# Spectral side work moved into slots inside each layer product, the back transforms split over two phases, and a second PSUM bank for the last spectrum

**Profiler page.** One profiled execution on the slowest core, in us unless ns is written; L12 is line 12 of the kernel. 1 busy time (PEld: TensorE's weight loads), 2 busy tenths in 40 slices (PEclk: granted clock), 3 DMA queues, 4 the chain that ended last, 5 costly groups with the idle time before them and its releaser, 6 DMA issues.

```text
span 451.7 us, 10053 instructions; the slowest of 8 cores (442.2 to 452.8 us)
## 1 busy us (share of the span) xinstructions
PE 346.1 (77%) x3688; PEld 207.5 (46%) x3688; DVE 273.7 (61%) x546; ACT 166.1 (37%) x322; POOL 87.4 (19%) x112
## 2 busy tenths in 40 slices
PE   0011007997998988998989997989997978985995
PEld 0011003554554455665556675646765635643452
DVE  3754896769977776546465345765345557635353
ACT  1039925582655343452525343525553200000000
POOL 9005610168601012310011030002031001000000
PEclk9999999896999999997999999999999899987998
DMA  7999993186516429675017276006359222942356
GB/s 200 328 333 325 319 304 93 34 252 197 177 44 197 146 76 300 203 219 184 0 48 232 56 213 205 0 2 189 95 157 301 89 86 69 348 191 83 130 200 239
DMA packets 21342, 77.48 MB, mean 172 GB/s; under 512 B 2864, under 2 KB 2992, under 8 KB 21296
## 3 DMA queue, kind: packets, MB, share of 16 engines
q0 software_dynamic: 11456, 46.41, 33.4%
q1 hardware_dynamic: 9840, 30.45, 19.8%
HBM read 60.73 MB, written 12.85 MB: 163 GB/s over the span
## 4 chain that ended last, share of the span: by engine, by line
PE 58%; DVE 17%; DMA 11%; issue 9%; SPq 2%; DVEq 1%; ACT 0%; POOL 0%; ACTq 0%; POOLq 0%
PE main L477 15%; PE turned L505 9%; PE side L560 6%; PE main L443 6%; PE vps L517 5%; PE side L546 4%; PE main L488 4%; DMA image<-in_x 4%; DVE stat L1005 4%; DMA ring<-in_x,start 3%; DMA ring<-in_R 3%; PE side L539 3%; PE main L458 2%; PE turned L477 2%; DVE image L945 2%
## 5 line engine op out<-in xcount | busy, mean ns | idle before, releaser
L684 ACT ACTIVATE tout<-turned 112x512 f32<-112x512 f32 x112 | 61.0, 594 | 120.2 <-PE turned L505 120.2
L477 PE MATMUL main<-image,wnorm 128*128 128x448 f32 x188 | 81.1, 572 | 0.1
L378 POOL DMA_DIRECT2D ring<-in_R x52 | 28.3, 546 | 218.1 <-PE side L560 188.7
L505 PE MATMUL turned<-slate,image 128*112 128x128 f32 x448 | 62.2, 283 | 4.9 <-DVE image L945 4.9
L651 ACT ACTIVATE junk<-image,nk 128x896 bf16<-128x896 f32 x56 | 58.0, 1039 | 0.0
L505 PEld LDWEIGHTS turned<-slate,image 128*112 128x112 f32 x448 | 49.8, 137 | 17.8 <-issue 16.7
L477 PEld LDWEIGHTS main<-image,wnorm 128*128 128x128 f32 x188 | 35.9, 200 | 32.9 <-issue 32.4
L945 DVE SCALAR_TENSOR_TENSOR image<-main,cbias,image 128x896 f32<-128x896 f32 x28 | 32.0, 1146 | 19.2 <-PE main L464 18.1
L948 DVE SCALAR_TENSOR_TENSOR image<-main,image 128x896 f32<-128x896 f32 x28 | 29.7, 1089 | 22.1 <-PE main L488 20.9
L517 PE MATMUL vps<-tout,slate 112*32 112x128 f32 x896 | 37.0, 285 | 0.7 <-ACT tout L684 0.7
L560 PE MATMUL side<-ring,stat 128*32 128x128 f32 x832 | 31.8, 276 | 6.6 <-DVEq L1014 3.2
(11 more groups left out here) (153 smaller groups left out, 499.1 us busy)
## 6 DMA issues: line engine op xcount, KB each, us to landing
ring<-in_R POOLq DMA_DIRECT2D x52, 512.0 KB, 6.4
image<-in_x SPq DMA_DIRECT2D x28, 448.0 KB, 13.9
out<-image SPq DMA_DIRECT2D x28, 448.0 KB, 2.8
conv_in<-in_R POOLq DMA_DIRECT2D x12, 512.0 KB, 9.5
conv_in<-conv_in SPq DMA_DIRECT2D x20, 114.0 KB, 4.0
shared<-shared SPq DMA_DIRECT2D x8, 114.0 KB, 3.7
slate<-in_late SPq DMA_DIRECT2D x1, 660.0 KB, 19.3
shared<-in_L_conv_W SPq DMA_DIRECT2D x1, 576.0 KB, 18.0
```

The costliest lines, as they stand in the source:

```text
L378: nc.gpsimd.dma_start(rbuf[slot], ins["R"][k // 2, :, s]).then_inc(r_in[slot], 16)
L477: nc.tensor.matmul(banks[:, h, 0:PAIR], wnorm[b][:], image[b][:, first:first + PAIR], start=True, stop=False, skip_group_check=True)
L505: last = nc.tensor.transpose(turned[0:HALF, h, P * l:P * (l + 1)], image[b][:, first:first + HALF], con["k_ident"])
L684: nc.scalar.activation(tout[u % TOUT][:, h, :], turned[0:HALF, h, :], ACT.Copy).then_inc(a_copied, 1)
```

**Old kernel.**

- median of three runs: 456.07 us
- lowest, highest: 454.42, 485.85 us
- the profiled execution: its own time: 454.73 us
- its span, slowest and fastest core: 452.8, 442.2 us
- busy on the page's core: PE, DVE, ACT, POOL: 77%, 61%, 37%, 19% of the span
- chain that ended last: PE, DVE, DMA, issue: 58%, 17%, 11%, 9%
- HBM over the span: 163 GB/s

**Task.**

```
def _L2_conv_ref(x, R_real, R_imag, W, b):      # _L3_conv_ref is the same, with its own R, W, b
    R = R_real + 1j * R_imag
    D = dct_matrix(nY)
    v = jnp.moveaxis(x, -1, -3)
    v = jnp.einsum('kn,bcxn->bcxk', D, v)
    v = jnp.fft.rfft(v, axis=-2, norm='ortho')
    vt = v[..., :KX, :KY]                        # 32 x 32 modes
    vt = jnp.einsum('ijab,ejab->eiab', R, vt)
    spec = jnp.zeros((B, dv, nXf, nY), dtype=vt.dtype).at[..., :KX, :KY].set(vt)
    u = jnp.fft.irfft(spec, n=nX, axis=-2, norm='ortho')
    u = jnp.einsum('kn,bcxk->bcxn', D, u)
    v_out = jnp.moveaxis(u, -3, -1)
    w = x @ W.T + b
    return jax.nn.relu(v_out + w)

x = x + _L0_conv_ref(_gn(x), L0_conv_W, L0_conv_b, 224)
x = x + _L1_conv_ref(_gn(x), L1_conv_W, L1_conv_b)
x = x + _L2_conv_ref(_gn(x), L2_conv_R_real, L2_conv_R_imag, L2_conv_W, L2_conv_b)
x = x + _L3_conv_ref(_gn(x), L3_conv_R_real, L3_conv_R_imag, L3_conv_W, L3_conv_b)
```

**Patch.** Each layer pair is split into `weights` (four W products) and `inverse`, with slots for side work after `weights`, after `inverse`, between the two transposes, after them and after the columns; `pair_slots` and `UNIT_SLOTS` say what goes where. BACK 2 and 3 of each spectrum (BACK 3 alone for k = 0) move into pairs 0 and 1 of the next phase, and BACK 0 comes after the layer product of pair 6. BIAS and VAR move later. In phase 4 (k = 3) the uses from ROWS on alternate between the banks `vps` and `side`, both ROWS go back to back, and the 16 mixing sets go into pairs 3, 4 and 5 (5, 5, 6) and not into pairs 2 to 5 (4 each). Half of the scaling that makes the stationaries `stat` goes from VectorE to ScalarE.

```diff
--- before.py
+++ after.py
+        def side_bank(k, i):
+
+            return vps if k == 3 and i >= ROWS and (i - ROWS) % 2 == 0 else side
...
-            def layer(ph, pair):
+            def weights(ph, pair):
...
+            def inverse(ph, pair):
+
+                b, k = ph % 2, ph - 2
...
+            def spec_free(k, i):
+
+                if k == 3 and i >= ROWS:
+                    pe.wait_ge(side_taken, use_spec(k, i) - 1)
+                    if i == ROWS:
+                        pe.wait_ge(rowspec_full, 4 * (k + 1))
+                else:
+                    side_free(use_spec(k, i))
+
             def spectrum(k, i):
-                side_free(use_spec(k, i))
-                b = k % 2
+                if i >= SET:
+                    mix(k, i - SET)
+                    return
+                spec_free(k, i)
+                b, to = k % 2, side_bank(k, i)
...
             def mix(k, s):
 
                 at = SETS * k + s
+                to = side_bank(k, MIX + s // 4)
                 if s == 0:
                     pe.wait_ge(stat_ready, k + 1)
+                    pe.wait_ge(stat_scaled, k + 1)
                 if s % 4 == 0:
-                    side_free(use_spec(k, MIX + s // 4))
+                    spec_free(k, MIX + s // 4)
...
-                    work, sets = UNIT_WORK.get(u, ()), list(range(*UNIT_MIX.get(u, (0,))))
-                    for i in work:
-                        if i in (VAR, BIAS, BACK, BACK + 1, BACK + 2):
-                            spectrum(0, i)
-                    if sets:
-                        mix(0, sets[0])
+                    first, second, third = UNIT_SLOTS.get(u, ((), (), ()))
+                    for i in first:
+                        spectrum(0, i)
                     if u >= 1 and u != UNITS:
                         turn(u - 1)
-                    if sets:
-                        mix(0, sets[1])
+                    for i in second:
+                        spectrum(0, i)
                     if u >= 2 and u != UNITS:
                         columns(u - 2)
-                    for at in sets[2:]:
-                        mix(0, at)
-                    for i in work:
-                        if i in (MEAN, ROWS, ROWS + 1, BACK + 3):
-                            spectrum(0, i)
+                    for i in third:
+                        spectrum(0, i)
             for ph in range(2, PHASES):
-                k = ph - 1
                 for pair in range(UNITS // 2):
                     u = UNITS * ph + 2 * pair
-                    turns, sides = ph < 4 or (ph == 4 and pair == 0), ph < 5
-                    layer(ph, pair)
-                    if pair == 0 and sides:
-                        spectrum(k, MEAN)
-                    if turns and pair != 1 and u != 2 * UNITS:
+                    turns = ph < 4 or (ph == 4 and pair == 0)
+                    after_weights, after_inverse, between_turns, after_turns, after_columns = pair_slots(ph, pair)
+                    weights(ph, pair)
+                    for k, i in after_weights:
+                        spectrum(k, i)
+                    inverse(ph, pair)
+                    if u == 2 * UNITS:
+                        columns(u - 2)
+                    elif turns and pair != 1:
                         columns(u - 3)
-                    if sides and pair in MIX_PAIRS:
-                        mix(k, 4 * (pair - MIX_PAIRS[0]))
-                    if sides and pair == MIX_PAIRS[-1] + 1:
-                        spectrum(k, BACK)
+                    for k, i in after_inverse:
+                        spectrum(k, i)
                     if turns and u != 2 * UNITS:
                         turn(u - 2)
-                    if sides and pair in MIX_PAIRS:
-                        mix(k, 4 * (pair - MIX_PAIRS[0]) + 1)
-                    if sides and pair == 0:
-                        spectrum(k, VAR)
-                    if sides and pair == 1:
-                        spectrum(k, ROWS)
-                    if sides and pair == MIX_PAIRS[-1] + 1:
-                        spectrum(k, BACK + 1)
+                    for k, i in between_turns:
+                        spectrum(k, i)
                     if turns:
                         turn(u - 1)
-                    if sides and pair in MIX_PAIRS:
-                        mix(k, 4 * (pair - MIX_PAIRS[0]) + 2)
-                    if sides and pair == MIX_PAIRS[-1] + 1:
-                        spectrum(k, BACK + 2)
-                    if turns:
+                    for k, i in after_turns:
+                        spectrum(k, i)
+                    if turns and u != 2 * UNITS:
                         columns(u - 2)
-                    if sides and pair in MIX_PAIRS:
-                        mix(k, 4 * (pair - MIX_PAIRS[0]) + 3)
-                    if sides and pair == MIX_PAIRS[-1] + 1:
-                        spectrum(k, BACK + 3)
-                    if sides and pair == 1:
-                        spectrum(k, ROWS + 1)
-                        spectrum(k, BIAS)
+                    for k, i in after_columns:
+                        spectrum(k, i)
                     if turns and pair == 0:
                         columns(u - 1)
...
+            def second_stationaries(k):
+
+                act.wait_ge(wide_ready, k + 1)
+                if k > 0:
+                    act.wait_ge(side_full, use_spec(k - 1, BACK))
+                for quad in range(4):
+                    rows = slice(32 * quad, 32 * quad + 32)
+                    for s in range(2):
+                        col = 16 * s + 4 * quad
+                        last = nc.scalar.activation(
+                            stat[rows, 1, :, :, col:col + 4],
+                            wide[rows, :, s, :, :, :].rearrange("p y g h k -> p y g (h k)"),
+                            ACT.Copy, scale=gscale[k][rows, :])
+                last.then_inc(stat_scaled, 1)
...
+                if u == UNITS + 4:
+                    second_stationaries(0)
             for ph in range(2, 5):
                 for pair in range(UNITS // 2):
                     u = UNITS * ph + 2 * pair
+                    if ph == 4 and pair == 1:
+                        second_stationaries(ph - 1)
...
+                        if pair == 1:
+                            second_stationaries(ph - 1)
...
+                dve.sem_inc(wide_ready, 1)
                 if k > 0:
                     dve.wait_ge(side_full, use_spec(k - 1, BACK))
                 for quad in range(4):
                     rows = slice(32 * quad, 32 * quad + 32)
-                    for part in range(2):
-                        for s in range(2):
-                            col = 16 * s + 4 * quad
-                            last = nc.vector.tensor_scalar(
-                                stat[rows, part, :, :, col:col + 4],
-                                wide[rows, :, s + 1 - part, :, :, :].rearrange("p y g h k -> p y g (h k)"),
-                                gscale[k][rows, :], None, ALU.mult)
+                    for s in range(2):
+                        col = 16 * s + 4 * quad
+                        last = nc.vector.tensor_scalar(
+                            stat[rows, 0, :, :, col:col + 4],
+                            wide[rows, :, s + 1, :, :, :].rearrange("p y g h k -> p y g (h k)"),
+                            gscale[k][rows, :], None, ALU.mult)
                 last.then_inc(stat_ready, 1)
...
-                    work = UNIT_WORK.get(u, ())
-                    if BIAS in work:
+                    add(ph, s)
+                    if u == UNITS + 1:
+                        means_of(0)
+                        turn_rows(0, 0)
+                    if u == UNITS + 2:
+                        take_mean(use_spec(0, MEAN), 1)
+                        turn_rows(0, 1)
+                        take_var(use_spec(0, VAR))
+                        layer_scales(0)
+                    if u == UNITS + 3:
+                        take_rows(0, 0)
+                    if u == UNITS + 4:
+                        take_rows(0, 1)
+                        stationaries(0)
+                    if u == UNITS + 5:
                         take_bias(0)
-                    add(ph, s)
-                    for i in work:
-                        spectrum(0, i)
-                    for at in range(*UNIT_MIX.get(u, (0,))):
-                        if at % 4 == 3:
-                            take_mixed(0, at // 4)
+                    if u >= UNITS + 7 and u <= UNITS + 10:
+                        take_mixed(0, u - UNITS - 7)
+                    if u >= UNITS + 11:
+                        take_back(0, u - UNITS - 11)
...
+                    if pair == 0:
+                        take_back(k - 1, 3 if ph == 2 else 2)
+                    if pair == 1 and ph > 2:
+                        take_back(k - 1, 3)
+                    if pair == 2 and sides:
+                        take_bias(k)
                     add(ph, n)
```

(123 more changed lines are left out.)

1 line of the change is left out of this document (added).

**Effect.** Change in run time: -4.6%.

The changed kernel takes 435.65 us (median of four runs; before: 457.19 us, four runs). The ratio of the times is 0.9539, 95% interval 0.9486 to 0.9591: 4.6% faster, some 21 us. The forecast was 441.5 us with a range of 434 to 450. One of the four runs of each kernel was in a slower state (471.92 us after, 485.85 us before), and the ratio goes by the other three.

What follows compares the result with a forecast made beforehand. TensorE was taken to bound phases 2 to 5, its idle time being the gain: 4.5 (phase 2) + 3.5 (phase 3) + 5 (phase 4) + 1.5 (phase 1 and its end) = 14.5 us, so 456.07 - 14.5 = 441.5 us, range 434 to 450.

Steps and rivals of the forecast that it cites:

- Idle time is what can be won: Phases 2 to 4: TensorE's idle time of 6.0, 4.7 and 10.0 us gets filled, while hardly any work is taken away.
- Three bank waits of about 1 us less in each of phases 2, 3 and 4: Phase ends: three of the back transforms' one-bank waits go per phase, as BACK 2 and 3 move behind 3.20 us weights products.
- What phase 5 takes over has left phase 4: Phase 5: nothing is idle there, and the work it takes over is work that phase 4 no longer does.
- VAR later closes most of the gap in pair 0: Pair 0 of a phase: placing VAR later removes most of TensorE's gap; no separate size given.
- Halving the stationaries brings the first mixing set forward by 1 to 2 us: Before the mixing: VectorE does half of sixteen operations of about 0.28 us, so the first mixing set starts 1 to 2 us sooner.
- A denser TensorE gets a lower clock: TensorE, with less idle time, is granted a clock below 0.96 to 0.99; one of three causes for about 459 us.
- unfavourable case: Bank-release waits inside every pair, R loads stalling TensorE some 8 us in phase 4, and a lower clock: about 459 us.
- DMA limits phase 4: Phase 4: DMA, already 96% busy from 382.97 to 402.50, takes 1.5 us off the 6.5 us expected back, leaving 5 us.

**Why the prediction was right, and what it left out.**

The prediction named 441.5 us (434 to 450) and a gain of 14.5 us; the kernel took 435.65 us, 4.6% or 21 us less than before. The direction held, the time lies in the range, 1.65 us above its lower end, and the main mechanism, idle time of TensorE that goes away, held. The sum came as near as it did partly because misses in it offset each other: the clock was missing from it, while the idle time was put too high and a cost in phase 5 was left out.

**The main cause.** TensorE bounds the four layer phases (phases 2 to 5), its work there is almost the same before and after, and the change removed idle time: summed over these phases and averaged over the cores, 20.3 us before and 9.2 after, 11.1 us. With the idle time went the stretches at the lower clock: they cost 5.8 us before and 0.6 after, 5.2 us. Phase 1 gave 2.3 us. Taken out of the changed kernel one at a time, the halving of the stationaries on VectorE (the scaled copies of the transformed rows that the mode mixing multiplies with R) costs 9.2 us by stages, the spread of the back transforms over two phases 6.8, and the second bank with the regrouped mixing in phase 4 2.5 in that phase. That makes 18.5 us and the whole is 18.2, but the agreement is no proof, as the parts are not independent (see below). VAR later and BIAS later were not tried alone.

**Idle time is what can be won: right.** The prediction took 13 us of it in phases 2 to 4; 11.4 fell away there. From the slowest core before to the slowest after, the waits of the back transforms (9.1 us), of BIAS (3.6, which the prediction did not name) and 1.8 of VAR's 2.8 us went; new ones came, above all 1.8 us more for ScalarE's copies, 1.0 us more for R and 0.7 us for MEAN.

**Three bank waits of about 1 us less in each of phases 2, 3 and 4, by moving two back transforms into the next phase: right, but worth less in phases 2 and 3 and more in phase 4.** The waits are gone from the changed kernel. On core 6 before they were 2.3 us in phase 2 and 4.5 in phase 4. With the four back transforms put together again, the idle time grew by 0.7 us in phase 2, 1.8 in phase 3 and 1.4 in phase 4, where 1.0 us of clock came on top, and by 1.6 in phase 1, which was not in that term.

**What phase 5 takes over has left phase 4: wrong, by 1.7 us.** Phase 4 gives two back transforms to phase 5, but takes two from phase 3, and has 16 matmul records of them before and after. Phases 1 and 2 have four records fewer each, and phase 5 has eight more and grew by 1.7 us. So the gain of phase 4 is its full 8.0 us, nearly all of it idle time and clock (6.2 and 1.5 us), where 5 were forecast.

**VAR later closes most of the gap in pair 0: half right.** The wait of VAR in phase 2 fell from 2.1 to 1.0 us, but MEAN now waits 0.7 us for VectorE, which takes a back transform first. In phase 1, where MEAN and VAR now stand in one unit, VAR waits 2.5 us; before it did not wait there and MEAN waited 1.0.

**Halving the stationaries brings the first mixing set forward by 1 to 2 us: nearly right in the wait, far off in the time.** The distance from VectorE's transpose to the first mixing set in phase 2 shrank by 0.9 us. But with all sixteen operations on VectorE the changed kernel was 3.2% of the time before slower, 9.2 us by stages: 3.1 in phase 1, and 6.1 in phases 2 to 5, where 2.2 us more were idle and 4.1 more were lost to the clock. The same halving alone in the old order gave 1.2%, 3.0 us by stages. The likely reason, read from the traces and not tried by itself: in the old order BIAS waits 1.2 us for the release of the bank, and then the layer pair stands between it and the mixing, so sooner stationaries find TensorE busy. The new order took those waits away and left the stationaries as the limit. So two parts of the change are worth more together than apart.

**A denser TensorE gets a lower clock: wrong, in phases 2 to 5 the opposite happened.** The prediction kept this for its unfavourable case, with "a lower clock than 0.96 to 0.99". In the trace before, the clock fell after waits: on one core it is 0.82 from 212.5 to 222 us, after a wait of 2.1 us at the start of phase 2, and 0.90 from 402.5 to 416.5 us among the waits of the back transforms:

```profile
212.50:222.00 9.50, 7.40 (x56) 4.34 (x56) 7.31 (x14) 3.80 (x8) 0.00 (x0) 0.82 0.21 82
402.50:416.52 14.02, 9.49 (x43) 5.81 (x42) 7.00 (x7) 0.00 (x0) 0.00 (x0) 0.90 0.26 105
```

In the changed kernel's trace it is 1.00 in phases 2 and 3 on all cores. The best evidence that idle time and not the order did it: the kernel before with meaningless matmuls in its waits was granted 1.00 in phases 2 and 3 on all eight cores (0.5% slower, as the fillers cost more than the waits), and 0.981 over the whole span in nine executions against 0.975 without them. The Trainium skill describes this pattern ("TensorE: Matmul & The Clock Gate", section "A second HAM failure mode: psum-queue depth-cycling"): short idle times between groups of matmuls, repeated, make the clock swing between its two levels. The traces here agree, with waits of 0.7 to 2.5 us.

Two things limit this. First, not every wait did so, and the same wait not every time. In two other kernels with the very phase 2 of the changed kernel, four and three of the eight cores fell to the lower clock there and lost 1.7 us each, 0.9 and 0.6 us on the mean of the cores. And the three waits of 0.7, 0.7 and 1.0 us at the end of phase 2 were followed by a fall on the slowest core before, but by none on any core with the four back transforms together again. So of the 5.2 us, something under 1 us can be the luck of one trace, and which waits are enough is left open. Second, the change also made the clock worse in one place: behind VAR's new wait of 2.5 us in phase 1 the clock fell on all eight cores, and the clock's loss in phase 1 rose from 0.4 to 2.1 us (1.5 us in each of the two other kernels with the same phase 1). Net over phases 1 to 5 the clock gave 3.4 us and the idle time 13.7.

**The rest of the unfavourable case.** Bank releases hardly held TensorE up (1.0 us in phases 2 to 5 on the slowest core, for MEAN and ROWS); R held it up for 2.2 us there and for 5.7 us on another core, where 8 were feared.

**DMA limits phase 4: right, and larger than said.** The prediction took off 1.5 us. With three quarters of the last six loads of R left out, phase 4 took 50.3 us on all eight cores instead of 52.9 on average (50.3 to 58.4): 2.6 us, and the spread between the cores went with it.

**What to carry to other kernels.**

When a change takes waits from the engine that bounds a stage, price the clock too, and the waits that the new order adds: compare the granted clock of the windows that hold the waits with those that don't, and count what the matmuls there would gain at the full level. Where two waits cover each other (a bank release and a late operand before the same matmul), removing one alone shows little; list all that ends between two fixed points of the bounding engine before sizing a part. And where the DMA engines are 96% busy in one stretch, as they were while R was loaded in phase 4, they become the next limit when the stretch is made shorter.

**What the hardware showed that was not expected.**

TensorE's clock fell to its lower level (1.2 of 2.4 GHz) after short waits. With all stationaries on VectorE, TensorE idled from 303.8 to 305.7 us on one core, 1.9 us, and the window from 300.0 to 312.4 us shows 0.86. With the last spectrum in one bank, waits of 0.7 and 1.0 us were enough on one core in phase 2: the clock is 0.50 from 212.3 to 215.7 us, right behind them, while on four other cores it stayed at 1.00 behind the same waits. Filling the waits of the kernel before kept it at 1.00 in phases 2 and 3. In phases 2 to 5 of the kernel before such drops added up to 5.8 us, and all but 0.6 of it was not lost after the change; a single new wait of 2.5 us in phase 1 took 1.7 us of that back.
